# The start-up of a fused attention and feed-forward kernel: one tile of x before the first turn instead of four, first weights in two halves from the staging tile, and the other tiles prepared in ones and twos during the first turns

## The chip, the cores and the metric

The kernel runs on one core of one Trainium2 chip. The metric is the device time of one execution in microseconds; the median of three runs counts. Times inside the execution are microseconds from the start of the profile's span. Engines are named as the profile names them: PE (TensorE), PEld (its weight loads), DVE (VectorE), ACT (ScalarE), POOL (GpSimd), SP (SyncE, which issues the DMAs).

## The reference

One transformer layer on x of shape (2, 1024, 512): x + LN(attention(LN(x))), then x + LN(FFN(LN(x))). Cut to what matters here:

```python
q = hidden_states @ Wq          # 512 -> 32 heads x 128
k = hidden_states @ Wk          # 512 -> 8 heads x 128
v = hidden_states @ Wv
gs = jax.nn.log_sigmoid(g) / GATE_NORM            # g = k
o_lin = gla_scan(softmax(q), softmax(k), v, gs)   # S = S * exp(g_t) + k_t v_t ; o = q_t S
y = sliding_window_attn(rope(q), rope(k), v)      # blocks of 64, each sees itself and the one before
o = (0.5 * y + 0.5 * o_lin).astype(bfloat16) @ Wo
...
dq1, dq2, dq3 = nf4_quant_dequant(w1), nf4_quant_dequant(w2), nf4_quant_dequant(w3)
h = silu(x @ dq1.T) * (x @ dq2.T);  out = h @ dq3.T
```

## The kernel before, in words

The 2048 rows of x are 16 tiles of 128. The attention is 128 **turns**: for each of 8 groups of heads (one key head and its 4 query heads), the 16 tiles. A turn t is pipelined over four turns: on PE it projects k and v of tile t (`project_kv`, 12 matmuls of 256 columns), then does the decays and the turned key of tile t-1 (`decays_and_krT`), the output projection of t-3 (`project_out`), the transposed probabilities and linear-attention scores of t-2, the turned query of t-1 (`turn_q`), the state of t-2, the window scores of t-1, and last projects q of tile t (`project_q`, 12 matmuls of 512 columns). DVE and ACT take each product out of PSUM, POOL (which cannot reach PSUM) adds the two halves of the rotary embedding (`rotate_q`, `rotate_k`), scales the softmaxes and makes low halves of weights (`split_low`). Each engine runs its own list, and semaphores alone tie the lists together. Turns 0 to 15 (`PEEL` = 4 steps of 4 turns) are written out, the next are a hardware loop, so the first turns may hold extra work.

Weights and normalised x are kept as two float16 halves, high and low, so each projection is three matmuls for each of four chunks. The high half is made by ACT (`first_high`, `x_high`, `split_high`), the low half by DVE (`first_low`, `x_low`) or POOL (`split_low`). A tile of x passes: statistics (DVE, `x_statistics`), inverse deviation (ACT, `x_deviation`), shift (DVE, `x_shift`), normalisation (ACT, `normalise_x`), four transposes (PE, `turn_x`), high half (ACT), low half (DVE).

Beside the turns runs the dequantisation of the FFN's weights, 33 pieces, one in four turns ("step"): DVE takes the block maxima (`nf4_blocks`), their reciprocals go through DRAM and come back spread (SP), DVE scales (`nf4_scaled`) and makes 15 threshold steps into `f_s`, POOL adds them up into `f_acc`. `NF4_STEPS_FIRST` and `NF4_STEPS` say which of the 15 lie in which of the four turns. After turn 127 the FFN follows, four groups of four tiles.

Before the first turn the kernel prepares: `load_x(0)` brings four tiles in one DMA, then come the identity and the first weights chunk by chunk, the first into `raw_qkv` and three into the staging tile `f_s`. All four tiles pass the whole chain before `project_kv` of turn 0, which waits for all of x's low halves, all first weights and all constants:

```python
            pe.wait_ge(s["x_lo"], STEP)
            pe.wait_ge(s["consts"], 96)
            pe.wait_ge(s["z_id"], 8)
            turns(pe, turn)
```

In turn 0 ACT and POOL also split the four first chunks of Wo, POOL between `rotate_k(0)` and `rotate_q(0)`.

## Time and profile before

| | us |
|---|---|
| median of three runs | 1845.12 (1844.63 to 1845.48) |
| the profiled execution | 1844.88 |
| its span in the trace | 1843.1 |
| PE busy | 1792.4 (97%) |
| DVE busy | 1449.3 (79%) |
| ACT busy | 1244.2 (68%) |
| POOL busy | 1196.7 (65%) |

The profiled execution's time is 1.8 us over its span, and 0.2 us under the median. A busy time is the sum of an engine's instructions; a high share on PE says that it had work in flight, and the stretches in which it had none stand in the list of waits and in the table by stretches.

### The profile page before, as it was taken

The numbers are of one execution on the slowest core, as the hardware profiler recorded it, in microseconds if no ns is written. First come the engines' busy times: TensorE is split into PE (matmuls) and PEld (weight loads), VectorE is DVE, ScalarE is ACT, GpSimd is POOL, SyncE is SP. The second block draws the span as 40 slices with busy tenths as digits, with TensorE's granted clock in tenths as the row PEclk, the third lists the DMA queues.
The fourth block names the chain that finished last, engine by engine and source line by source line (L and its number), as shares of the span: only waits on it lengthen the run. The fifth ranks groups of instructions, "written<-read, shape, count | busy, mean of one in ns | idle before, by whom it ended". The sixth has DMA issues, their size and how long they took to land.

```text
span 1843.1 us, 40913 instructions
## 1 busy us (share of the span) xinstructions
PE 1792.4 (97%) x10671; PEld 1176.1 (64%) x10671; DVE 1449.3 (79%) x3534; ACT 1244.2 (68%) x4998; POOL 1196.7 (65%) x1164
## 2 busy tenths in 40 slices
PE   4899999999999999999999999999999999999997
PEld 3567677777777677777767777767766645444443
DVE  5999999999999999999999999999999945212212
ACT  5788777777777777777777777777767745212211
POOL 2677777777777777777777777777667646212111
PEclk8999999999999999999999999999999999999999
DMA  6111111111111111111111111110210060000000
GB/s 232 53 36 46 45 52 46 46 47 47 46 44 50 44 44 44 44 49 48 44 44 44 44 45 50 44 44 31 89 31 31 25 204 31 29 1 23 0 23 23
DMA packets 85450, 90.66 MB, mean 49 GB/s; under 512 B 14216, under 2 KB 56456, under 8 KB 85384
## 3 DMA queue, kind: packets, MB, share of 16 engines
q1 hardware_dynamic: 85384, 89.88, 16.0%
q8 instruction: 29, 0.48, 0.1%
q14 instruction: 37, 0.30, 0.1%
HBM read 76.65 MB, written 13.18 MB: 49 GB/s over the span
## 4 chain that ended last, share of the span: by engine, by line
PE 73%; issue 12%; DVE 7%; POOL 4%; ACT 4%; DMA 0%; DVEq 0%; POOLq 0%; ACTq 0%
PE bank L1352 23%; PE bank L1341 10%; PE bank L1381 5%; PE bank L1323 5%; PE bank L1420 5%; PE bank L1399 5%; PE bank L1481 3%; PE bank L1314 3%; PE bank L1409 3%; PE bank L1391 3%; POOL hl L606 2%; PE bank L1499 2%; DVE f_s L1051 2%; PE bank L1402 1%; POOL f_acc L560 1%
## 5 line engine op out<-in xcount | busy, mean ns | idle before, releaser
L560 POOL TENSOR_TENSOR f_acc<-f_acc,f_s 128x513 f32<-128x513 f32 x429 | 493.4, 1150 | 33.0 <-DVE f_s L1058 0.8
L1352 PE MATMUL bank<-wh,xh 128*128 (+2 forms) x1024 | 335.8, 328 | 6.7 <-DVE cumh L1200 6.0
L1352 PE MATMUL bank<-wl,xh 128*128 (+2 forms) x1024 | 335.7, 328 | 0.0
L1352 PE MATMUL bank<-wh,xl 128*128 (+2 forms) x1024 | 335.5, 328 | 0.0
L1051 DVE TENSOR_SCALAR f_s<-f_nrm 128x513 f32<-128x513 f32 x480 | 296.0, 678 | 4.0 <-POOL f_acc L560 0.5
L657 ACT ACTIVATE qe<-bank,nqm 128x128 f32<-128x128 f32 x512 | 180.9, 366 | 108.5 <-DVE qs L913 107.3
L544 POOL TENSOR_TENSOR pr<-pr,rp 128x512 f32<-128x512 f32 x128 | 133.2, 1040 | 135.6 <-DVE rp L984 135.4
L1481 PE MATMUL bank<-xh,w 128*128 (+3 forms) x704 | 218.6, 379 | 1.4 <-ACT sg L839 1.4
L1210 DVE SCALAR_TENSOR_TENSOR hf<-bank,sg 128x512 f32<-128x512 f32 (+1 forms) x44 | 30.3, 689 | 223.1 <-PE bank L1481 207.2
L606 POOL TENSOR_TENSOR hl<-hf,hh 128x512 f16<-128x512 f32 (+1 forms) x44 | 50.9, 1156 | 234.8 <-ACT hh L845 234.8
L1341 PE MATMUL bank<-wh,oT 128*128 (+1 forms) x512 | 194.2, 379 | 2.5 <-DVE xl L1117 2.1
L1341 PE MATMUL bank<-wl,oT 128*128 (+1 forms) x512 | 194.2, 379 | 0.0
L692 ACT ACTIVATE pr<-bank,pmx 128x128 f32<-128x128 f32 x512 | 180.1, 364 | 6.6 <-DVE pmx L977 5.8
L526 POOL TENSOR_TENSOR qc<-qc,qs 128x512 f32<-128x512 f32 x128 | 163.3, 1275 | 18.6 <-DVE qs L913 10.3
L537 POOL TENSOR_TENSOR qe<-qe,rq 128x512 f32<-128x512 f32 x128 | 147.0, 1149 | 0.5 <-DVE rq L972 0.5
L1352 PEld LDWEIGHTS bank<-wh,xl 128*128 (+1 forms) x1024 | 100.5, 98 | 67.3 <-issue 1.4
L1352 PEld LDWEIGHTS bank<-wl,xh 128*128 (+1 forms) x1024 | 100.5, 98 | 66.9 <-issue 1.1
L1352 PEld LDWEIGHTS bank<-wh,xh 128*128 (+1 forms) x1024 | 100.8, 98 | 61.5 <-issue 8.9
L531 POOL TENSOR_TENSOR kc<-kc,ks 128x128 f32<-128x128 f32 x128 | 58.3, 455 | 121.9 <-DVE ks L913 114.7
L1381 PE MATMUL bank<-krT,qrT 128*128 128x128 f32 x1024 | 136.4, 277 | 0.0
L1481 PE MATMUL bank<-xl,w 128*128 (+3 forms) x352 | 133.5, 379 | 0.0
L1399 PE MATMUL bank<-qtT,sr 128*128 128x512 f32 x256 | 131.1, 594 | 0.0
(175 smaller groups left out, 4649.1 us busy)
## 6 DMA issues: line engine op xcount, KB each, us to landing
f_blk<-wa SPq DMA_DIRECT2D x33, 325.0 KB, 2.9
f_raw<-wb SPq DMA_DIRECT2D x33, 256.0 KB, 2.7
dequantised<-f_w SPq DMA_DIRECT2D x33, 256.0 KB, 2.0
w<-dequantised SPq DMA_DIRECT2D x33, 256.0 KB, 4.3
raw_qkv<-wq SPq DMA_DIRECT2D x29, 256.0 KB, 2.5
raw_o<-wo SPq DMA_DIRECT2D x29, 256.0 KB, 2.6
f_recb<-scales SPq DMA_DIRECT2D x99, 64.0 KB, 2.6
f_absb<-scales SPq DMA_DIRECT2D x99, 64.0 KB, 2.6
```

What stands on the lines that cost most here:

```text
L526: nc.gpsimd.tensor_tensor(qc[:, r, :], qc[:, r, :], qs[:, r, :], ALU.add).then_inc(s["qrope_p"], 1)
L537: nc.gpsimd.tensor_tensor(v, v, rq[:, r, :].unsqueeze(2).to_broadcast([P, GRP, P]), ALU.mult).then_inc(s["qn_p"], 1)
L544: nc.gpsimd.tensor_tensor(v, v, rp[:, r, :].unsqueeze(2).to_broadcast([P, GRP, P]), ALU.mult).then_inc(s["pn_p"], 1)
L560: nc.gpsimd.tensor_tensor(in_rows(f_acc[:]), in_rows(f_acc[:]), step_rows(step), ALU.add).then_inc(s["f_ad"], 1)
L657: last = nc.scalar.activation(qe[:, r, h * P:(h + 1) * P], PQ[:, h * P:(h + 1) * P], ACT.Exp, bias=nqm[:, r, h:h + 1], scale=1.0 / WSCALE, ...
L692: last = nc.scalar.activation(pr[:, r, j * P:(j + 1) * P], SC[:, j * P:(j + 1) * P], ACT.Exp, bias=pmx[:, r, j:j + 1], accum_out=psm[:, r, ...
L1051: nc.vector.tensor_scalar(step_rows(k % 8), in_rows(f_nrm[:]), float(BOUND[k]), float(DELTA[k]), ALU.is_gt, ALU.mult).then_inc(s["f_sd"], 1)
L1341: last = nc.tensor.matmul(PW[:], oT[:, t.p % 2, h].rearrange("p b n -> p (b n)"), w[:, sl + h, QW + KVW:WW], start=(h == 0 and k == 0), st ...
L1352: last = nc.tensor.matmul(dst, av, w[:, sl + c, lo:hi], start=(n == 0), stop=(n == 3 * NC - 1))
L1381: last = nc.tensor.matmul(SC[:, j * P:(j + 1) * P], qrT[:, r, b, 2 * hp:2 * hp + 2, :].rearrange("p h n -> p (h n)"), keys, start=False, s ...
L1399: nc.tensor.matmul(PO[:], sr[:, r, :], qtT[:, r].rearrange("p b h n -> p (b h n)"), start=True, stop=False)
L1481: last = nc.tensor.matmul(dst[0:n, :], w12[c][:, ww, "gu".index(kind), d, 0:n], x4, start=(k == 0), stop=(k == 3 * NC - 1))
```

## The change

SP loads tile 0 of x alone, then the identity, then the first weights in two halves of two chunks each, all into the staging tile; then tiles 1 to 3, the constants in another order (`winmask` into `qtT`, `causal` into `pr`), and the loads of tiles 8 to 15 move behind the first piece's reciprocals. Before turn 0 only tile 0 passes the whole chain, and tile 1 as far as its normalisation. Tiles 1, 2 and 3 are turned in turns 0 and 1; the statistics of the others come two tiles at a time in turns 0, 1, 2, 4, 6, 8, 10 in place of four at a time ahead of turn 0 and in turns 2 and 6. The casts of the constants move from ahead of the turns into DVE's turn 0. The first chunks of Wo are split in turns 1 and 2 instead of turn 0. Of the first piece of the dequantisation, turns 1, 2 and 3 make 4, 5 and 6 threshold steps where they made 2, 6 and 7.

```diff
-NF4_STEPS_FIRST = (range(0, 0), range(0, 2), range(2, 8), range(8, 15))
+X_BATCHES = ((0,), (1,), (2, 3), (4, 5), (6, 7), (8, 9), (10, 11), (12, 13), (14, 15))
+X_BATCH_STATS = {2: 4, 4: 5, 6: 6, 8: 7, 10: 8}
+X_BATCH_DEVIATION = {3: 4, 5: 5, 7: 6, 9: 7, 11: 8}
+X_BATCH_SHIFT = {1: 3, 3: 4, 5: 5, 7: 6, 9: 7, 11: 8}
+NF4_STEPS_FIRST = (range(0, 0), range(0, 4), range(4, 9), range(9, 15))
...
-        w_raw = [raw_qkv[:]] + [stage[:, 1536 + 768 * j:2304 + 768 * j] for j in range(NC - 1)]
-        o_raw = [raw_o[:], pa[:, 0, :], pa[:, 1, :], qtT[:, 0].rearrange("p b h n -> p (b h n)")]
+        w_raw = [stage[:, 768 * j:768 * j + 768] for j in range(NC)]
+        win_raw = qtT[:].rearrange("p a b h n -> p (a b h n)")
+        causal_raw = pr[:, 0, :]
+        o_raw = [pa[:, 0, :], pr[:, 1, :], pa[:, 1, :], raw_o[:]]
...
+        early_x = {0: ((1, X1),), 1: ((2, PW), (3, X1))}
...
+            def load_first(half):
+                cs = slice(2 * half, 2 * half + 2)
+                dst = stage[:, 0:NC * (QW + KVW)].rearrange("p (c n) -> p c n", c=NC)[:, cs, :]
+                for part, lo, hi in zip(first_parts, (0, QW, QW + P), (QW, QW + P, QW + KVW)):
+                    sp.dma_start(dst[:, :, lo:hi], part[:, cs, 0, :]).then_inc(w_raw_in[half], 16)
...
                 if c == 0:
                     store_rows(0)
                     load_blocks(1)
                     load_reciprocals(0, 0)
+                    load_x(2)
                     load_maxima(0, 0)
+                    load_x(3)
+                    load_out(0, 1, NC)
...
                 rotate_k(t)
-                if n == 0:
-                    for job in range(NC):
-                        split_low(job, 3)
                 if l1.real():
                     softmax_q(l1)
                     nf4_add(l1)
+                if n == 2:
+                    for job in range(2, NC):
+                        split_low(job, 3)
...
             act.preload_act_table_set("natural_log_exp_and_others")
+            x_deviation(0)
             first_high(0)
+            normalise_x(0)
             first_high(1)
-            x_deviation(0)
-            for t in range(STEP):
-                normalise_x(t)
             first_high(2)
+            x_high(0, X0)
             first_high(3)
-            for t in range(STEP):
-                x_high(t, x_bank[t])
+            x_deviation(1)
+            normalise_x(1)
             turns(act, turn)
...
+                for tile, tb in early_x[n] if n in early_x else ():
+                    x_low(tile, tb)
+                if n == 0:
+                    x_shift(2)
+                    dve.wait_ge(tables, 64)
+                    nc.vector.tensor_copy(identb[:], ident[:]).then_inc(s["z_id"], 1)
+                    nc.vector.tensor_copy(cumh[:], cum).then_inc(s["z_id"], 1)
+                    nc.vector.tensor_copy(win[:].rearrange("p a n -> p (a n)"), win_raw).then_inc(s["z_id"], 1)
...
+                if number(t) == 0:
+                    pe.wait_ge(tables, 64)
+                    pe.wait_ge(s["z_id"], 6)
...
+                if number(t) in range(STEP):
+                    pe.wait_ge(s["x_lo"], number(t) + 1)
...
             pe.wait_ge(s["id_in"], 16)
-            for t in range(STEP):
-                turn_x(t, x_bank[t])
-            pe.wait_ge(s["x_lo"], STEP)
-            pe.wait_ge(s["consts"], 96)
-            pe.wait_ge(s["z_id"], 8)
+            turn_x(0, X0)
             turns(pe, turn)
```

Where instructions move, engine by engine. First SP, from its first DMA (`rows` holds x; `raw_qkv` and `f_s` are the staging tiles of the weights). Before:

```order
L333 DMA rows<-x 128x4x512
L426 DMA ident<-identc 128x128
L336 DMA raw_qkv<-wq 128x512
L337 DMA raw_qkv<-wk 128x128
L338 DMA raw_qkv<-wv 128x128
L336 DMA f_s<-wq 128x512
```

The same place in the changed kernel:

```order
L447 DMA rows<-x 128x512
L448 DMA ident<-identc 128x128
L351 DMA f_s<-wq 128x2x512
L351 DMA f_s<-wk 128x2x128
L351 DMA f_s<-wv 128x2x128
```

A second such half follows, and only then tiles 1 to 3 of x; twelve issues of weights have become six. Next DVE, from its first statistics to the first instruction of turn 0 (`kmx`, the maximum of the keys): before,

```order
L1080 BN_STATS x_st<-rows 128x6 x4
L1083 BN_AGGR x_mv<-x_st 128x2 x4
L1086 TENSOR_SCALAR x_sd<-x_mv 128x4
L1183 SCALAR_TENSOR_TENSOR wl<-raw_qkv,wh 128x768
L1092 SCALAR_TENSOR_TENSOR x_shift<-x_mv,x_rs 128x4
L1183 SCALAR_TENSOR_TENSOR wl<-f_s,wh 128x768
L1117 TENSOR_TENSOR xl<-bank,xh 128x4x128 x4
L1183 SCALAR_TENSOR_TENSOR wl<-f_s,wh 128x768 x2
L1196 CAST identb<-ident 128x128
L1198 CAST win<-f_s 128x1024
L1199 CAST cau<-f_s 128x512
L1200 CAST cumh<-f_s 128x130
```

and in the changed kernel:

```order
L1137 BN_STATS x_st<-rows 128x6
L1140 BN_AGGR x_mv<-x_st 128x2
L1143 TENSOR_SCALAR x_sd<-x_mv 128x1
L1149 SCALAR_TENSOR_TENSOR x_shift<-x_mv,x_rs 128x1
L1254 SCALAR_TENSOR_TENSOR wl<-f_s,wh 128x768 x3
L1175 TENSOR_TENSOR xl<-bank,xh 128x4x128
L1254 SCALAR_TENSOR_TENSOR wl<-f_s,wh 128x768
```

Three of four statistics, three of four low halves of x and all casts have gone from ahead of the last low half of a weight. Last POOL, from `rotate_k` of turn 0 (`kc`) to that of turn 1 (`wl` are low halves of weights, `qc` is the rotated query): before,

```order
L531 TENSOR_TENSOR kc<-kc,ks 128x128
L550 TENSOR_TENSOR wl<-raw_o,wh 128x512
L550 TENSOR_TENSOR wl<-pa,wh 128x512 x2
L550 TENSOR_TENSOR wl<-qtT,wh 128x512
L550 TENSOR_TENSOR wl<-raw_qkv,wh 128x256
L526 TENSOR_TENSOR qc<-qc,qs 128x512
L531 TENSOR_TENSOR kc<-kc,ks 128x128
```

and in the changed kernel the same stretch:

```order
L560 TENSOR_TENSOR kc<-kc,ks 128x128
L555 TENSOR_TENSOR qc<-qc,qs 128x512
L560 TENSOR_TENSOR kc<-kc,ks 128x128
```

Then the changed kernel's POOL in turn 2, to `softmax_p` of tile 1 (`pr`), with the sums of the dequantisation (`f_acc`):

```order
L555 TENSOR_TENSOR qc<-qc,qs 128x512
L579 TENSOR_TENSOR wl<-pa,wh 128x512
L579 TENSOR_TENSOR wl<-pr,wh 128x512
L560 TENSOR_TENSOR kc<-kc,ks 128x128
L566 TENSOR_TENSOR qe<-qe,rq 128x512
L586 TENSOR_TENSOR f_acc<-f_s 128x513
L589 TENSOR_TENSOR f_acc<-f_acc,f_s 128x513 x2
L579 TENSOR_TENSOR wl<-pa,wh 128x512
L579 TENSOR_TENSOR wl<-raw_o,wh 128x512
L573 TENSOR_TENSOR pr<-pr,rp 128x512
```

The rotation of the first query (`qc`) now stands directly behind the first key, and the four low halves of Wo lie in turn 2, two on each side of the first additions.

## Rows read from the trace of the kernel before

**Rows 1.** The page: the span, and one row of DMA issues (KB, median us to landing).

```profile
span 1843.1 us, 40913 instructions
...
f_recb<-scales SPq DMA_DIRECT2D x99, 64.0 KB, 2.6
```

**Rows 2.** Table by stretches: length, busy us of PE, PEld, DVE, ACT, POOL; PEclk, DMA, GB/s.

```profile
20.70:27.70 7.00, 6.31 (x24) 3.07 (x24) 4.50 (x17) 3.49 (x13) 0.45 (x1) 0.67 1.03 377
27.70:43.60 15.90, 10.04 (x47) 6.38 (x48) 7.03 (x20) 12.12 (x43) 9.54 (x10) 0.68 0.27 72
43.60:55.40 11.80, 10.30 (x69) 7.42 (x67) 11.51 (x26) 9.43 (x40) 3.96 (x4) 1.00 0.03 8
55.40:70.30 14.90, 12.25 (x76) 8.26 (x75) 14.62 (x40) 10.22 (x39) 8.70 (x9) 1.00 0.29 86
70.30:83.70 13.40, 12.12 (x75) 8.21 (x74) 11.84 (x31) 9.53 (x41) 12.35 (x13) 1.00 0.09 21
83.70:97.10 13.40, 12.01 (x76) 8.15 (x75) 11.96 (x27) 9.61 (x42) 8.81 (x9) 1.00 0.30 78
108.60:121.90 13.30, 11.78 (x75) 8.19 (x74) 13.09 (x36) 10.31 (x41) 8.66 (x9) 1.00 0.11 31
133.80:213.70 79.90, 79.90 (x512) 57.09 (x511) 75.36 (x183) 65.81 (x274) 58.36 (x59) 1.00 0.17 49
```

**Rows 3.** Waits of PE in the first 60 us: total, times, longest.

```profile
PE bank L1352 <- DVE cumh L1200: 6.0, 1, 6.0
PE bank L1314 <- POOL qc L526: 5.0, 1, 5.0
```

**Rows 4.** Timeline before and into turn 0: start, us, engine, line, operation.

```profile
6.07 2.47 DVE L1080 BATCH_NORM_STATS2 x_st<-rows 128x6 f32<-128x512 f32 x4 [3.93 <-DMA rows<-x]
...
8.71 0.84 ACT L821 ACTIVATE wh<-f_s 128x768 f16<-128x768 f32 x1 [0.29 <-DMA f_s<-wv]
...
10.12 2.94 ACT L732 ACTIVATE xn<-rows,x_shift,x_rs 128x512 f32<-128x512 f32 x4 [0.23 <-DVE x_shift L1092]
...
14.43 2.01 ACT L737 ACTIVATE xh<-bank 128x512 f16<-128x512 f32 x4
15.03 2.48 DVE L1117 TENSOR_TENSOR xl<-bank,xh 128x512 f16<-128x512 f32 x4 [4.07 <-ACT xh L737]
17.43 1.82 DVE L1183 SCALAR_TENSOR_TENSOR wl<-f_s,wh 128x768 f16<-128x768 f32 x2
...
20.24 0.23 DVE L1200 CAST cumh<-f_s 128x130 f16<-128x130 f32 x1
...
23.48 0.29 DVE L918 TENSOR_REDUCE kmx<-bank 128x1 f32<-128x128 f32 x1
```

**Rows 5.** Table by stretches, DMA alone: length, PEclk, share, GB/s.

```profile
2.00:18.00 16.00, 1.00 1.03 358
```

**Rows 6.** Timeline of turns 0 and 1.

```profile
26.43 0.31 ACT L647 ACTIVATE kabs<-kabs 128x128 f32<-128x128 f32 x1
...
28.00 1.15 POOL L550 TENSOR_TENSOR wl<-raw_o,wh 128x512 f16<-128x512 f32 x1 [3.10 <-ACT wh L719]
...
28.75 0.65 DVE L940 TENSOR_REDUCE qmx<-bank 128x4 f32<-128x512 f32 x1
...
29.66 0.63 ACT L719 ACTIVATE wh<-pa 128x512 f16<-128x512 f32 x1
...
33.28 1.26 POOL L526 TENSOR_TENSOR qc<-qc,qs 128x512 f32<-128x512 f32 x1
...
34.60 1.12 PE L1314 MATMUL bank<-ident,qc 128*128 128x128 f32 x4 [5.05 <-POOL qc L526]
...
43.26 0.69 DVE L940 TENSOR_REDUCE qmx<-bank 128x4 f32<-128x512 f32 x1 [2.01 <-PE bank L1352]
```

**Rows 7.** Timeline of turn 3: POOL's additions.

```profile
65.52 7.62 POOL L560 TENSOR_TENSOR f_acc<-f_acc,f_s 128x513 f32<-128x513 f32 x6
```

**Rows 8.** Timeline of turn 3: DVE's threshold steps.

```profile
67.72 3.65 DVE L1051 TENSOR_SCALAR f_s<-f_nrm 128x513 f32<-128x513 f32 x6
```

More of the change, by code:

```diff
@@ L423, in load_w3 @@
                 sp.dma_start(w3[c][:], dq[piece_number(c, 2)]).then_inc(w3_in[c][0], 16)
-            load_x(0)
+            sp.dma_start(rows[:, 0:1, :], x_rows[:, 0:1, :]).then_inc(x_first, 16)
             sp.dma_start(ident[:], identc).then_inc(s["id_in"], 16)
-            for job in range(NC):
-                load_first(job)
-            for dst, src in ((cos[:], cosc), (sin[:], sinc), (stage[:, 0:1024], winmask), (stage[:, 1024:1536], causal),
-                             (cum, cumsum), (keep[:], keepc)):
-                sp.dma_start(dst, src).then_inc(s["consts"], 16)
+            for half in range(2):
+                load_first(half)
+            sp.dma_start(rows[:, 1:STEP, :], x_rows[:, 1:STEP, :]).then_inc(x_in[0], 16)
+            sp.dma_start(cos[:], cosc).then_inc(s["consts"], 16)
+            sp.dma_start(sin[:], sinc).then_inc(s["consts"], 16)
+            sp.dma_start(cum, cumsum).then_inc(tables, 16)
+            sp.dma_start(win_raw, winmask).then_inc(tables, 16)
+            load_blocks(0)
             load_x(1)
+            sp.dma_start(causal_raw, causal).then_inc(tables, 16)
+            sp.dma_start(keep[:], keepc).then_inc(tables, 16)
+            load_qkv(0, 1, NC)
             for job in range(NC):
                 sp.dma_start(o_raw[job], wo_v[job, 0]).then_inc(o_raw_in[job], 16)
-            load_blocks(0)
             load_piece(0)
-            load_x(2)
-            load_x(3)
             for c in range(NC):
-                load_weights(c, 1, NC + c)
+                if c:
+                    load_weights(c, 1, NC + c)
                 if c == 0:
@@ L588, in turn @@
                     residual(n - LAST - 5)
-                if not (isinstance(t.i, int) and t.i >= LATE):
+                if n == 1:
+                    split_low(NC, 0)
+                if n != 0 and not (isinstance(t.i, int) and t.i >= LATE):
                     split_low(t.i + NC, t.p)
@@ L796, in turn @@
                 k_exps(t)
+                if n == 1:
+                    x_deviation(3)
+                for tile, tb in early_x[n] if n in early_x else ():
+                    x_high(tile, tb)
                 if n == 0:
-                    for job in range(NC):
-                        split_high(0, job, 3)
+                    x_deviation(2)
+                    for tile in X_BATCHES[2]:
+                        normalise_x(tile)
                 if x_tile_at(n):
@@ L805, in turn @@
                     nf4_high(t.i - 1)
+                if n == 2:
+                    for job in range(2, NC):
+                        split_high(0, job, 3)
                 if l1.real():
                     p_exps(l1)
-                if not (isinstance(t.i, int) and t.i >= LATE):
+                if n == 1:
+                    split_high(0, NC, 0)
+                if n != 0 and not (isinstance(t.i, int) and t.i >= LATE):
                     split_high(t.i, t.i + NC, t.p)
+                if n == 1:
+                    copy_ktT(l1)
+                    for job in range(2):
+                        split_high(0, job, 3)
                 if n is not None and STEP <= n + 3 < TILES:
@@ L1453, in turn @@
                     turn_x(x_tile_at(n), PW)
+                for tile, tb in early_x[n] if n in early_x else ():
+                    turn_x(tile, tb)
                 if item_at(n):
```

113 lines of the change are left out of this document (67 added, 46 removed).

## The prediction

> **What bounds the kernel now.** I read the table by stretches first. Its edges in [rows 2] are the starts of PE's key projection in turns 0 to 6, then turn 7 to 8 and turns 9 to 16. From turn 9 on PE is busy 79.90 of 79.90 us, at full granted clock: PE sets the pace of a steady turn, and whatever time the start-up gives back is kept, if PE does not wait elsewhere for it. Before that PE is not full. From 20.7 to 97.1 the six rows add up to 63.0 us busy in 76.4: 13.4 us of nothing, and in turns 0 and 1 the granted clock is 0.67 and 0.68, that is partly at 1.2 GHz. The first projection only starts at 20.7. So three things can be won: the start, the holes, the low clock. The list of waits then says what ended the two longest holes [rows 3]: 6.0 us until DVE's cast `cumh`, which is the last thing ahead of turn 0, and 5.0 us until POOL's rotated query.
>
> The timeline shows why the start is late [rows 4]: DVE's four statistics, ACT's four normalisations (2.94), four high halves (2.01) and DVE's four low halves (2.48) all stand ahead of the last weights' low halves (until 19.2), then the casts until 20.5. The loads are not slow: 358 GB/s over 16 us [rows 5].
>
> **The change, part by part.**
>
> *The start.* SP now loads 1.11 MB before the first half of the weights is complete and 1.90 MB before the second. Before, 1.90 MB was also what stood ahead of the weight chunk that ACT took up at 8.71 [rows 4], so the second half lands at 8.7, the first about 6.3 (0.79 MB less at 358 GB/s is 2.2 us). Tile 0 lands before 4. ACT: high half of chunk 0 at 6.3 to 7.1 (0.84), normalise tile 0 to 7.9 (2.94/4), chunk 1 to 8.7, chunk 2 to 9.5, high half of x to 10.1 (2.01/4), chunk 3 to 10.9. DVE: low halves (1.82/2 each) of chunks 0 to 2 end at 10.6, x's low half (2.48/4) at 11.2, chunk 3 at 12.2. PE starts the key projection at 12.2 in place of 20.7: 8.5 us earlier. The six issues in place of twelve change nothing, the queue was full either way.
>
> *Turn 0.* The key's maximum follows 2.76 us behind the projection's start, as before (20.7 to 23.48), so 15.0. DVE's key products, and behind them two more statistics (1.2 and small ones), hide under ACT's chain, which ended 3.26 after the maximum (26.43 and 0.31, [rows 6]): 18.2. Then DVE: the decays, three instructions as wide as the maximum (0.29 each), 0.9; low half of tile 1, 0.6; shift 0.2; three casts, 1.1 (before, from the end of the last low half at 19.25 to 20.5 for four, the `causal` cast among them): 21.0. These 1.9 us are added work on the path. The casts wait for all four tables; 5.7 MB stand ahead of the last, at 358 GB/s from 2 us that is 17.9, some 19 with its completion, so 2 us of cover. Then the query: before, its maximum began at 28.75, 0.65; with the two rotary products, as wide as it, the query takes 1.9. Now 21.0 to 22.9. POOL began the rotation only at 33.28 [rows 6], since four low halves of Wo (1.15 each, 4.6 in all) and a part of the next weights stood in front. They are gone from there, so it starts at 22.9: 10.4 us earlier. Where they go is priced under turn 2.
>
> *Turn 1.* From POOL's rotation to the next query maximum before: 33.28 to 43.26, 10.0 us, with PE at the low clock for most of it. Into this stretch the change puts eight transposes of x (0.9 at the full clock, twice that at the low one), DVE's statistics of two tiles (1.4) and two low halves (1.3). DVE's own part of these 10 us is about 5 (7.03 busy in the whole 15.9 of the second row of [rows 2]), so 2.7 more fit. At 2.4 GHz the 12 query matmuls of 512 columns take 2.6, at 1.2 twice that. Ends: 8.5 us (all at full clock) and 11.0 (low, with the transposes). I take 9.3: maximum at 32.2, 11.1 us earlier. Behind it DVE does query 1.9, `gla_q` 0.6, scaling 0.9 and four threshold steps where there were two (3.65/6 = 0.61 each, [rows 8]): 5.8, so 1.2 is given back; turn 2's key maximum comes at 38.0, 9.9 earlier than before.
>
> The scaling needs the block reciprocals back from DRAM. DVE makes them at 24; the scaling comes at 34.7. Before, it stood some 17 us behind them (from just ahead of 28.75 to 2.4 after 43.26). Nothing shows the trip to be shorter than that, so the price lies between 0 and 6 us. I take 0: one landing is 2.6 us [rows 1], two of them and nine issues fit into 10.7.
>
> *Turn 2.* ACT takes two chunks of Wo at the end of turn 1 and two in turn 2, each two instructions of 0.63 [rows 6]: 2.5 and 2.5. The first pair stands ahead of the query's exponentials, on which DVE, the window scores and the next projection wait. Bounds: 0 (before, ACT waited for DVE there) and 2.5. I take 1.3. POOL carries four low halves (4.6) and three additions where it had one (7.62/6 = 1.27 each, [rows 7]): 7.1 us more in a turn in which it was busy 3.96 and 8.70 us in stretches of 11.8 and 14.9 [rows 2], so most of it fills idle time; I take 0.8 as late. DVE has two tiles of statistics in place of four (1.2 less) and five steps in place of six (0.6 less), which gives 1.8 back. 9.9 - 1.3 - 0.8 + 1.8 = 9.6: turn 3's key projection on PE at 55.4 less 9.6, 45.8.
>
> *Turns 3 to 5.* In the rows from 55.4 to 97.1 PE loses 1.3 to 2.7 us a turn, and DVE (14.62 of 14.90) and POOL (12.35 of 13.40) are the full ones in turn. The change takes one step and one addition out of each of turns 3 and 4: 0.6 on DVE, 1.27 on POOL, each time. It adds one pair's statistics to turn 4 (1.4). I give 2 x 1.3 from POOL in these three turns: turn 6 starts at 84.9 in place of 97.1, **12.2 us** earlier.
>
> *Turns 6 to 11.* Before, four statistics in turn 6 cost PE 1.5 us in turn 7 (11.78 of 13.30). Now two tiles each lie in turns 6, 8 and 10. DVE is busy 75.36 us in seven steady turns, 10.8 each, and a pair makes it 12.2 against PE's 11.5: 0.7 over, and made good in the turn behind. I take 0.4 won in turn 7 and 0.4 lost after. From there nothing differs.
>
> *The sum.* 8.5 (start) + 1.9 (turn 0) + 0.7 (turn 1) - 1.2 + 1.8 - 1.3 - 0.8 (turns 1 and 2) + 2.6 (turns 3 to 5) + 0 = 12.2 us. The profiled execution took 1844.88, 1.8 over its span [rows 1] and 0.24 under the median of the runs. 1844.9 - 12.2 = **1832.7**; for the median I say 1832.8.
>
> **A rule against the change.** The rows show full rate with loads of 64 and 256 KB in the queue. The Trainium skill, "DMA: Bandwidth & Descriptors", section on bandwidth, says that a load should be at least 1 MiB for 75% of peak, and gives 138 GB/s at 64 KB. By it the four 128 KB loads of keys and values would run some 2.4 us later than I count, an estimate, and the time would be 1835.2. The trace does not agree so far: its 64 KB loads lie in a stretch at 358 GB/s.
>
> **The rivals.**
> - *The clock and ACT hold turn 1 and 2* (0.13). PE starts earlier, but stands between its pieces until about 35, and stays at the low clock: turn 1's stretch takes 11.0 and not 9.3, and ACT's whole 2.5 shows. Gain 12.2 - 1.7 - 1.2 = 9.3: 1835.6, range to 1838. For it speaks the 0.68 in the second of [rows 2]; against it, less standing than before. "TensorE: Matmul & The Clock Gate" in the Trainium skill, Part 1, says the throttled state is the default and activity releases it; the rows from 43.6 on, all 1.00, agree.
> - *PE catches up more* (0.10). The holes in turns 3 to 5 close, as POOL has less to add: another 1 to 3 us, 1830.5.
> - *The reciprocals come late* (0.05). DVE stands at the scaling with everything queued behind: up to 6.3 us lost, 1839.
> - *The small loads do not stream* (0.03). If each of the four 128 KB loads took a landing of 2.6 us by itself, 10.4 in place of 1.5, the start is 9 us later and only the rest is won: 1841.7, within 0.2%.
> - *DVE pays for all that was moved* (0.03). Statistics, low halves and casts moved into turns 0 and 1 are 5.9 us; if all of it lay on the path and nothing came from POOL, 8.5 - 5.9 = 2.6: 1842.3, no change.
> - *Slower* (0.03): the steady turns lose their step. DVE has 0.6 us of room per turn (75.36 of 79.90 over seven). If the new order of arrival leaves one wait per turn in the loop, the 112 turns from 16 on multiply it: it decides from 0.11 us a turn, and at 0.2 the time is 1855. Against it: before, PE fell into a turn without waits from turn 9 on, out of a rough start.
>
> **How the numbers follow.** The likeliest case (0.63) spans 1831 to 1834.5. About 0.2% (3.7 us) is what a measurement of this kernel can tell from no change. Faster: 0.63 + 0.13 + 0.10 + 0.05 = 0.91; same 0.06; slower 0.03. The range from 1829.5 to 1838 takes in the likeliest, the catching up and the clock case, and leaves out the rest.
>
> **What would show it.** PE's first key projection at 12 (right if 11.5 to 13); POOL's first rotation of a query at 23; the second query maximum at 32; turn 3's projection at 46, turn 6's at 85, turn 16's some 12 us before 213.7. In the list of waits, 6.0 on `cumh` and 5.0 on `qc` are gone, with about 3 us left for the latter. The granted clock of turns 0 and 1 tells the first rival; a wait of DVE for `f_recb` the third; a wait of DVE or PE for `winmask`, `causal` or `keepc` would say that the tables' cover of 2 us did not hold. The prediction is wrong if turn 6 is on time but a later row shows PE idle.

## The result and the profile after

The changed kernel took 1838.94 us (median of 7 runs, 1836.43 to 1839.42) against 1844.63 for the kernel before on the same chip: ratio 0.9967, 95% interval 0.9957 to 0.9977. It is faster by 5.7 us, where 12.2 were forecast; the time lies above the range. The profiled execution took 1836.43, the fastest of the seven, so its rows show some 2.5 us more gain than the median.

PE's list of waits in the first 60 us after (us in total, times, longest), against [rows 3]:

```profile
PE bank L1361 <- ACT xn L774: 8.8, 1, 8.8
PE bank L1421 <- DVE wl L1254: 3.6, 1, 3.6
PE bank L1383 <- POOL qc L555: 2.8, 2, 2.2
```

The 6.0 on `cumh` is gone and the 5.0 on `qc` is 2.8, as forecast. The timeline of the start and of the first queries, against [rows 4, 6]:

```profile
7.07 0.84 ACT L878 ACTIVATE wh<-f_s 128x768 f16<-128x768 f32 x1 [2.19 <-DMA f_s<-wv]
...
9.90 0.84 ACT L878 ACTIVATE wh<-f_s 128x768 f16<-128x768 f32 x1 [0.56 <-DMA f_s<-wv]
...
12.32 0.95 DVE L1254 SCALAR_TENSOR_TENSOR wl<-f_s,wh 128x768 f16<-128x768 f32 x1
13.42 0.37 PE L1421 MATMUL bank<-wh,xh 128*128 128x256 f16 x1 [3.57 <-DVE wl L1254]
...
21.10 0.22 DVE L1226 CAST cumh<-f_s 128x130 f16<-128x130 f32 x1
21.84 0.68 DVE L997 TENSOR_REDUCE qmx<-bank 128x4 f32<-128x512 f32 x1
...
23.79 1.26 POOL L555 TENSOR_TENSOR qc<-qc,qs 128x512 f32<-128x512 f32 x1 [6.10 <-DVE qs L970]
```

PE's first key projection starts at 13.42 (12.2 forecast, and outside the 11.5 to 13 that was to count as right), the first query's rotation at 23.79 (22.9 forecast, 33.28 before). Then the table by stretches, its edges again the starts of PE's key projection: turns 2 to 3, 6 to 7, 7 to 8, and so on to turn 12, against [rows 2]:

```profile
31.70:44.90 13.20, 10.71 (x69) 7.33 (x67) 11.86 (x30) 12.88 (x43) 12.75 (x13) 1.00 0.58 183
...
84.50:96.80 12.30, 12.09 (x75) 8.13 (x74) 11.86 (x32) 10.24 (x42) 9.41 (x9) 1.00 0.10 34
96.80:110.10 13.30, 12.32 (x76) 8.34 (x75) 11.94 (x30) 9.45 (x42) 9.64 (x10) 1.00 0.11 31
110.10:121.60 11.50, 11.50 (x76) 8.23 (x75) 10.55 (x29) 10.21 (x43) 9.83 (x10) 1.00 0.09 25
121.60:134.50 12.90, 11.77 (x75) 8.17 (x74) 12.62 (x30) 9.74 (x42) 5.68 (x6) 1.00 0.27 76
134.50:146.90 12.40, 12.18 (x75) 8.19 (x74) 11.95 (x32) 10.33 (x42) 9.41 (x9) 1.00 0.13 35
146.90:160.10 13.20, 12.22 (x75) 8.29 (x74) 11.84 (x30) 9.35 (x41) 9.57 (x10) 1.00 0.11 30
```

Turn 3 starts at 44.9 (45.8 forecast) and turn 6 at 84.5 (84.9 forecast), 12.6 us ahead of before. But five of the next six turns are longer than 11.5. Turn 12 starts at 160.1, and in the kernel before at 168.4: 8.3 are left. Before, turn 7 alone was long (13.30), and turn 8 a little (11.9). So 4.3 us are lost in turns 6 to 11, where the forecast counted nothing.

The same three marks follow for the experiments: the start of PE's key projection in turns 3, 6 and 12 in the profiled execution of each, in us, and the difference of the last two. The median and the ratio are those of the runs. The profile of the changed kernel is its fastest execution, with full clock in turns 1 and 2; most of the others had the low clock there (below), so its turns 3 and 6 compare with theirs only with that in mind. The stretch from 6 to 12 is not touched by it, save in e_fours.

| kernel | median | ratio (95%) | turn 3 | turn 6 | turn 12 | 6 to 12 |
|---|---|---|---|---|---|---|
| before | 1844.63 | 1 | 55.4 | 97.1 | 168.4 | 71.35 |
| changed | 1838.94 | 0.9967 (0.9957-0.9977) | 44.9 | 84.5 | 160.1 | 75.66 |
| e_beforepairs | 1846.68 | 1.0013 (1.0004-1.0022) | 53.8 | 93.3 | 170.0 | 76.79 |
| e_statsend | 1836.50 | 0.9953 (0.9940-0.9967) | 49.1 | 86.2 | 160.0 | 73.84 |
| e_fours | 1839.18 | 0.9971 (0.9959-0.9982) | 47.8 | 89.0 | 163.4 | 74.42 |
| e_place | 1834.21 | 0.9940 (0.9927-0.9954) | 49.0 | 86.7 | 158.0 | 71.31 |
| e_quarter | 1838.69 | 0.9968 (0.9955-0.9980) | 48.2 | 87.1 | 162.5 | 75.41 |
| e_nosd | 1838.50 | 0.9963 (0.9950-0.9977) | 47.6 | 86.7 | 162.2 | 75.52 |
| e_quarter_nosd | 1835.54 | 0.9953 (0.9939-0.9966) | 48.0 | 86.4 | 159.2 | 72.78 |
| e_sdlate | 1840.79 | 0.9978 (0.9969-0.9987) | 47.7 | 87.5 | 163.8 | 76.29 |
| e_quarter_sdlate | 1838.31 | 0.9962 (0.9948-0.9975) | 48.1 | 87.6 | 161.5 | 73.84 |
| e_gapfill | 1837.05 | 0.9962 (0.9948-0.9975) | 46.1 | 84.3 | 159.9 | 75.63 |
| e_end_gap | 1833.71 | 0.9940 (0.9926-0.9954) | 46.9 | 83.5 | 157.4 | 73.87 |
| e_place_gap | 1832.77 | 0.9939 (0.9926-0.9953) | 45.9 | 85.1 | 156.5 | 71.32 |
| e_place_warm | 1833.34 | 0.9942 (0.9928-0.9955) | 45.9 | 85.2 | 156.5 | 71.30 |
| e_place_gap_nosd | 1833.06 | 0.9937 (0.9924-0.9951) | 46.4 | 85.7 | 156.9 | 71.25 |
| e_chunks | 1840.61 | 0.9978 (0.9969-0.9987) | 47.6 | 87.7 | 163.4 | 75.66 |
| e_oldsteps | 1840.15 | 0.9972 (0.9961-0.9983) | 49.1 | 89.3 | 164.7 | 75.35 |
| e_wo0 | 1844.74 | 0.9999 (0.9990-1.0008) | 53.6 | 92.1 | 167.9 | 75.73 |
| e_before_wo | 1841.61 | 0.9985 (0.9976-0.9994) | 51.8 | 92.5 | 163.9 | 71.38 |

### The profile page after: what moved, and what is told of

Its sections match the earlier page's. It is cut to its first block, busy times and chain, and to the rows that moved or that the text cites. A ratio compares the mean times of both kernels' runs of the same rounds, so it can differ in the third digit from the quotient of the medians.

```text
span 1834.6 us, 40931 instructions
## 1 busy us (share of the span) xinstructions
PE 1790.3 (98%) x10670; PEld 1173.5 (64%) x10671; DVE 1449.1 (79%) x3544; ACT 1245.8 (68%) x5008; POOL 1199.2 (65%) x1164
## 4 chain that ended last, share of the span: by engine, by line
PE 70%; issue 13%; DVE 8%; ACT 6%; POOL 2%; DMA 0%; DVEq 0%; SPq 0%; POOLq 0%; ACTq 0%
PE bank L1421 22%; PE bank L1410 10%; PE bank L1452 5%; PE bank L1392 5%; PE bank L1493 5%; PE bank L1472 5%; PE bank L1552 4%; PE bank L1383 3%; PE bank L1482 3%; PE bank L1464 3%; DVE f_s L1108 2%; POOL hl L641 2%; PE bank L1570 2%; ACT qe L693 1%; PE bank L1475 1%
```

## Experiments: where the statistics stand

**e_beforepairs**: the kernel before, with tiles 8 to 15 in pairs.

```diff
-                if n in (2, 6):
-                    x_statistics({2: 2, 6: 3}[n])
...
+                if n in (4, 6, 8, 10):
+                    x_statistics({4: 2, 6: 3, 8: 4, 10: 5}[n])
```

> The kernel before, with one part of the change alone: tiles 8 to 15 get their statistics in pairs in turns 4, 6, 8 and 10, placed ahead of the threshold steps, in place of four at a time at the end of turns 2 and 6. Theory A: 3 to 4.5 us lost in turns 4 to 12, a little won in turns 2 and 7, so slower than the kernel before by 1.5 to 4 us, 1846 to 1848.5. Rival (spreading costs nothing, the loss after turn 6 comes from arriving earlier): 1844.6 within 0.7.

2.1 us slower than before, with turns 6 to 12 at 76.79 against 71.35. The loss comes with the pairs, without the new start. The profile shows turn 6 reached 3.8 us earlier, since turn 2's four statistics are gone, and all of it and more lost again.

**e_statsend**: the changed kernel, with the pairs of `X_BATCH_STATS` at the end of DVE's turn.

```diff
-                if n in X_BATCH_STATS:
-                    x_statistics(X_BATCH_STATS[n])
...
                     nc.vector.tensor_copy(cau[:], causal_raw).then_inc(causal_d, 1)
+                if n in X_BATCH_STATS:
+                    x_statistics(X_BATCH_STATS[n])
```

> The changed kernel, but each later pair of statistics stands at the end of DVE's turn, behind the query's work, instead of ahead of the threshold steps. Theory D (the place in the turn costs, because the statistics delay the query's products and the turned scores of the same turn): the waits of PE for qtT and pr in turns 6, 10 and 11 go, 1.5 to 3 us less than the changed kernel, 1836 to 1837.5. Rival A (the sum on DVE in turns 8 and 10 costs, not the place): under 0.7 us of change, with the wait only moved to the next turn's kt.

2.4 us less; 1.8 of it in turns 6 to 12. PE's waits from 84 to 165 us, in the changed kernel and then in this one:

```profile
PE bank L1392 <- DVE qtT L1017: 1.6, 4, 0.6
PE bank L1475 <- DVE kt L1009: 1.1, 1, 1.1
PE bank L1464 <- POOL pr L573: 0.8, 2, 0.4
```

```profile
PE bank L1475 <- DVE kt L1009: 1.8, 3, 1.1
PE bank L1392 <- DVE qtT L1017: 0.5, 2, 0.2
```

In the middle of a turn the statistics stand ahead of the query's work (`qtT`), for which PE waits; at its end most of that wait and the one for `pr` are gone, and 0.7 of it comes back as waits for the next turn's `kt`.

**e_fours**: fewer and larger batches in the middle of turns 4 and 6.

```diff
-X_BATCHES = ((0,), (1,), (2, 3), (4, 5), (6, 7), (8, 9), (10, 11), (12, 13), (14, 15))
-X_BATCH_STATS = {2: 4, 4: 5, 6: 6, 8: 7, 10: 8}
+X_BATCHES = ((0,), (1,), (2, 3), (4, 5), (6, 7), (8, 9, 10, 11), (12, 13, 14, 15))
+X_BATCH_STATS = {2: 4, 4: 5, 6: 6}
...
```

> The changed kernel, but tiles 8 to 15 get their statistics four at a time in turns 4 and 6 and none in turns 8 and 10. Theory A (the pairs in turns 8 and 10 make DVE late for PE, 3.9 us of the excess between turns 9 and 12 in the changed kernel's trace): PE's projections from turn 9 to 12 lie 11.5 us apart again, some of it is paid in turns 4 to 7, and the time falls by 1.5 to 3.5 us against the changed kernel, to 1835.5 to 1837.5. Rival B (all of the shortfall is the start and the granted clock of the first turns): no change, 1838.9. Rival C (DVE's total alone decides, wherever it lies): no change, the holes only move to turns 4 to 7.

No change: turns from 8 on ran at 11.53, but what the later pairs had cost was lost before: turn 6 comes at 89.0, and turn 7 takes 15.9 us, with the clock low in a part of it (0.79 from 107 to 110 us, 0.65 from 110 to 113). Since the clock fell in turn 7, where the changed kernel's did not, the run does not tell the three theories apart.

**e_place**: the changed kernel, statistics where before had them: tiles 4 to 7 in turn 1, 8 to 11 and 12 to 15 by four at the end of turns 2 and 6.

```diff
+X_BATCHES = ((0,), (1,), (2, 3), (4, 5, 6, 7), (8, 9, 10, 11), (12, 13, 14, 15))
+X_BATCH_STATS = {2: 4, 6: 5}
...
             load_piece(0)
+            load_x(2)
...
-                if n in X_BATCH_STATS:
-                    x_statistics(X_BATCH_STATS[n])
...
                     nc.vector.tensor_copy(cau[:], causal_raw).then_inc(causal_d, 1)
+                if n in X_BATCH_STATS:
+                    x_statistics(X_BATCH_STATS[n])
```

> The changed kernel with the statistics where the kernel before has them: tiles 4 to 7 in turn 1, 8 to 11 at the end of turn 2 (their load ahead of the reciprocals), 12 to 15 at the end of turn 6, four at a time. Theory G (what counts is how much preparation lies behind turn 4, where DVE is the full engine; in turns 1 and 2 PE stands anyway): turns 4 to 12 lose 3 us less, turns 1 and 2 lose 1 to 2 of it, 1836.5 to 1838. Theory C (DVE's total alone): 1838.9. If the earlier turns have no room either: up to 1840.

4.7 us less than the changed kernel, and turns 6 to 12 take 71.31, what they took before. The whole loss of 4.3 hangs on how the statistics are spread: from turn 4 on four tiles in place of eight, in one batch in place of four, and at the end of a turn. The place alone is worth 1.8 of it (e_statsend); amount and number of batches no run separates. At 11.53 us a turn, six turns are 69.2: four tiles in one batch cost 2.1 us over that, six tiles in three pairs 6.5.

## Experiments: what a small instruction of DVE waits for

In the changed kernel x's shift, two numbers in each partition, lasts 0.81 us in turn 5. From the timeline:

```profile
82.02 1.28 POOL L586 TENSOR_TENSOR f_acc<-f_s 128x513 f32<-128x513 f32 x1 [2.27 <-DVE f_dq L1123]
82.50 0.81 DVE L1149 SCALAR_TENSOR_TENSOR x_shift<-x_mv,x_rs 128x2 f32<-128x2 f32 x1
```

POOL's addition ends at 83.30, the shift at 83.31. The group's mean in turns 6 to 11 is 0.39. `x_sd` (the deviation's first step, epsilon added to two variances) lasts 0.17 in turns 6, 8 and 10: it comes when POOL's addition is about to end or has ended. Turn 6:

```profile
95.36 1.15 POOL L589 TENSOR_TENSOR f_acc<-f_acc,f_s 128x513 f32<-128x513 f32 x1
96.37 0.17 DVE L1143 TENSOR_SCALAR x_sd<-x_mv 128x2 f32<-128x2 f32 x1
```

The next kernels ask what such an instruction costs.

**e_quarter**: statistics of tiles 8 to 15 over 128 of 512 columns; the other three quarters of the sum are left out, so the normalisation of these tiles is another.

```diff
-                    nc.vector.bn_stats(st[:, t, :], rows[:, t, :]).then_inc(sst, 1)
+                    nc.vector.bn_stats(st[:, t, :], rows[:, t, 0:P] if kind == "x" and t >= 8 else rows[:, t, :]).then_inc(sst, 1)
```

> The changed kernel, but the statistics of tiles 8 to 15 read only the first 128 of 512 columns, so three quarters of that sum are left out (0.43 us less on DVE for each tile, 2.6 us in turns 6, 8 and 10 and 0.9 in turn 4). Theory A (DVE's time in these turns is what PE waits for): the time falls by 2 to 3.5 us, to 1835.4 to 1837. Rival (the order and the semaphores of the batches cost, not their time): under 0.7 us.

No change, though each pair's statistics fell from 1.28 to 0.48 us. The timeline of turn 6 shows where the saving went:

```profile
96.69 2.44 POOL L589 TENSOR_TENSOR f_acc<-f_acc,f_s 128x513 f32<-128x513 f32 x2
97.46 0.48 DVE L1137 BATCH_NORM_STATS2 x_st<-rows 128x6 f32<-128x128 f32 x2
97.86 0.30 DVE L1140 BATCH_NORM_AGGREGATE x_mv<-x_st 128x2 f32<-128x6 f32 x2
98.19 0.96 DVE L1143 TENSOR_SCALAR x_sd<-x_mv 128x2 f32<-128x2 f32 x1
99.07 2.46 DVE L1108 TENSOR_SCALAR f_s<-f_nrm 128x513 f32<-128x513 f32 x4
```

`x_sd` now comes while POOL adds, and ends with it (99.15 and 99.13): 0.96 in place of 0.17, just what was saved. In turns 8 and 10 it takes 0.71 and 0.97. So the three pairs save 2.4 us and `x_sd` takes 2.1 of it back, and turns 6 to 12 fall by 0.25.

The Trainium skill, "SBUF — State Buffer", section "SBUF: two separate sides", says that DVE and GpSimd share one pair of ports as an exclusive lock, held for a whole instruction, and that a DVE operation takes it in a 2-port mode, or, against a GpSimd operation that reads SBUF, with two SBUF inputs. The rows agree in this: `x_shift`, with two SBUF inputs, and `x_sd` do not end before POOL's instruction. That `x_sd`, with one input, ran in a 2-port mode is not shown. Not every DVE instruction is tied: the statistics (0.48) and their aggregation (0.30) in the rows above run while POOL adds, and so do the threshold steps, at 0.61 each beside POOL's six additions [rows 7, 8].

**e_sdlate** and **e_quarter_sdlate**: `x_sd` alone moved to the end of the turn, with full and with quarter statistics.

```diff
+                if kind == "x" and 6 <= tiles[0]:
+                    return
                 nc.vector.tensor_scalar(sd[:, ts], mv[:, ts, 1], eps, None, ALU.add).then_inc(svar, 1)
...
+                if n in X_BATCH_STATS:
+                    late_deviation(X_BATCH_STATS[n])
```

> The changed kernel, but the small addition behind each later pair of statistics (x_sd) stands at the end of DVE's turn; the statistics stay where they are. Theory J (a small DVE instruction with operands in SBUF alone does not finish before the POOL addition in flight, so it ties DVE to POOL; x_sd took 0.17 us in the changed kernel's trace where it met the end of an addition, 0.7 to 0.97 with the statistics cut to a quarter): here little changes, 1838.0 to 1839, since x_sd already met the ends. Rival K (the place of the whole batch decides): 1838.9, and the gain of the run with everything at the end comes from the statistics' 1.2 us ahead of the query's work.

> As before, with the statistics of tiles 8 to 15 cut to a quarter too (three quarters of that sum left out). Theory J: what the cut saves on DVE is no longer given back at x_sd, so the time is 2 to 3 us under the same kernel without the cut, 1835.5 to 1837. Rival L (DVE's time in turns 6, 8 and 10 does not bind at all): no difference, 1838.5 to 1839.

The first came out 1.9 us slower, which I had not expected. At its new place `x_sd` meets another instruction of POOL, the query's rotation. The timeline of turn 6:

```profile
104.44 1.27 POOL L555 TENSOR_TENSOR qc<-qc,qs 128x512 f32<-128x512 f32 x1
104.88 0.85 DVE L1151 TENSOR_SCALAR x_sd<-x_mv 128x2 f32<-128x2 f32 x1
```

The same happens in turn 10 (0.86), and `x_shift` in turns 7 and 11 lasts 0.94 where it was 0.17 and 0.18 in the changed kernel; turns 6 to 12 are 0.6 longer, and turn 12 takes 12.28 for 11.53. That these four make up all of the 1.9 is not shown. Between these two kernels the quarter does pay: 2.5 us; turns 6 to 12 fall from 76.29 to 73.84. That is the first theory's 2 to 3, from a base 1.9 us higher than it reckoned with.

**e_nosd** and **e_quarter_nosd**: `x_sd` of tiles 4 to 15 left out, ScalarE's logarithm adds epsilon; the second with the quarter statistics too.

```diff
-                inverse_deviation("x", s["x_var"], s["x_ln"], s["x_rs"], slice(tiles[0], tiles[-1] + 1), b + 1)
...
+                nc.scalar.activation(stats["x"][2][:, ts], stats["x"][1][:, ts, 1], ACT.Ln,
+                                     bias=epst[:]).then_inc(s["x_ln"], 1)
...
+                if kind == "x" and 4 <= tiles[0]:
+                    return
                 nc.vector.tensor_scalar(sd[:, ts], mv[:, ts, 1], eps, None, ALU.add).then_inc(svar, 1)
```

> The changed kernel, where the small VectorE instruction that adds epsilon to the variances (x_sd, 128x2) is left out for tiles 4 to 15 and ScalarE's logarithm adds epsilon as its bias instead: five VectorE instructions of two numbers per partition are gone, at the same places. Theory A (VectorE's small instruction stands until GpSimd's addition in flight ends, 0.7 to 1.0 us each): some 3 to 4 us of VectorE's time go, and 1.5 to 3 us of the whole: 1836 to 1837.5. Theory B (they cost their own 0.15 us): 5 x 0.15 = 0.75 us at most, so 1838.2 to 1839, no change.

> The changed kernel with both edits: statistics of tiles 8 to 15 over 128 of 512 columns (the rest is left out of the computation), and x_sd left out, with epsilon added by ScalarE. The quarter of the statistics alone changed nothing (1838.7) and x_sd left out alone nothing (1838.5). In the profile of the first, x_sd lasts 0.7 to 1.0 us in turns 6 to 10, in the changed kernel 0.17. Theory A (the small instruction stands until GpSimd's addition in flight ends, and so ate the saving): now the saving of 0.97 us in each of four pairs comes out, 2 to 3 us less: 1836 to 1837. Theory B (these turns are not bound by VectorE at all): 1838.5 again.

The first gave nothing (turns 6 to 12 at 75.52): the first theory priced `x_sd` at 0.7 to 1.0, but in the changed kernel it meets at most the last 0.15 us of an addition in turns 6, 8 and 10 and lasts 0.17. The second settles it: the quarter that alone gave nothing gives 3 us (1838.5 to 1835.5) once `x_sd` is not there to stand still, and turns 6 to 12 fall from 75.66 in the changed kernel to 72.78. That is 2.9, and DVE's work is shorter by 0.80 in the statistics and 0.17 in `x_sd` for each of three pairs, 2.9 too. So DVE's time in these turns is paid nearly in full, and what it saves is lost where a small instruction runs into POOL.

## Experiments: the clock in turns 1 and 2

**e_gapfill**: 16 additional transposes of the identity in turn 1, behind PE's key projection and decays; nothing reads them.

```diff
+            def dummies(count):
+                for _ in range(count):
+                    nc.tensor.transpose(PW[:, 0:P], ident[:], ident[:])
...
                     decays_and_krT(l1)
+                if n == 1:
+                    dummies(16)
```

> The changed kernel with 16 transposes of the identity into a free PSUM bank, in the hole of PE in turn 1 where it waits for the rotated query; nothing reads them. Theory E (most executions lose 2.5 us because the granted clock falls for one stretch in turns 1 and 2, the profiled one at 1836.4 being one in which it did not): every run has the mean granted clock 0.998 and takes 1836 to 1837. Rival F (the spread between the executions has another cause): clock and time as the changed kernel, 1838.9 with 0.996.

1.9 us less, for work that does nothing (1.91 us of PE, in a hole of 2.2). The table by stretches shows the clock first in the profiled (fastest) execution of the changed kernel, then in that of e_statsend, which has the same instructions up to there:

```profile
25.00:28.60 3.60, 2.50 (x21) 2.47 (x23) 3.53 (x14) 3.47 (x17) 1.51 (x3) 1.00 0.30 65
28.60:32.00 3.40, 3.40 (x22) 1.98 (x21) 2.90 (x10) 3.34 (x15) 0.44 (x1) 1.00 0.35 110
```

```profile
25.00:28.60 3.60, 2.78 (x12) 2.32 (x13) 3.12 (x13) 3.28 (x16) 1.45 (x2) 0.54 0.31 90
28.60:32.00 3.40, 3.40 (x15) 2.45 (x14) 2.74 (x7) 2.28 (x10) 0.00 (x0) 0.50 0.26 75
```

At 0.50, that is 1.2 GHz, PE gets through 15 matmuls in the second stretch in place of 22, and turn 2 starts at 34.46 in place of 31.66. PE had stood 2.2 us for `qc` just before. Whether the clock falls differs between executions of one kernel: of seven of the changed kernel one has a mean granted clock of 0.998 and takes 1836.43, six have 0.996 and take 1838.2 to 1839.4; e_sdlate took 1840.8 at 0.996 and 1838.2 and 1838.4 at 0.998. With the hole filled all five have 0.997 or 0.998 and take 1836.1 to 1837.8. That is 1.9 of the 2.5: in e_gapfill's profile the clock falls in turn 2 in its place (0.81 from 35.4 to 42.4 us).

**e_end_gap**, **e_place_gap**: this edit with e_statsend's and with e_place's.

> The changed kernel with the later pairs of statistics at the end of DVE's turn and the 16 transposes in PE's hole in turn 1. If the two findings are independent their gains add: 1838.9 - 2.4 - 1.9 = 1834.6, between 1833.8 and 1835.5. If the statistics at the end only helped in executions with a low clock, 1836.5.

> The statistics where the kernel before has them, and the 16 transposes in PE's hole in turn 1. The gains of the two add if they are independent: 1834.2 - 1.9 = 1832.3, between 1831.5 and 1833. If in that kernel DVE bounds turns 1 to 3 whatever PE's clock: 1834.2.

5.2 and 6.2 us less than the changed kernel, where the single gains add up to 4.3 and 6.6. So they add nearly, the first pair to a little more than its sum (0.1 below its range), the second to a little less. e_place_gap, 1832.77, has the lowest median here and beats both kernels, with interval 0.9926 to 0.9953 against before; in its profile the granted clock is 1.00 from 18 to 60 us.

**e_place_warm**: the same with 8 transposes ahead of tile 0's and 7 behind them.

> The same with 8 more transposes of the identity ahead of tile 0's and 7 more between these and the first projection. If they raise the granted clock before the first projection, it takes 1.3 us in place of 2.5 and the first key maximum comes 1.2 earlier: 1831, between 1830.5 and 1832. If the clock rises no earlier, or DVE and ACT do not follow, as the run without them.

**e_place_gap_nosd**: e_place_gap without `x_sd`.

> The best kernel so far (statistics four at a time at the places of before, 16 additional transposes in turn 1's hole, 1832.8 us) with the same edit: three instructions x_sd (tiles 4 to 7, 8 to 11, 12 to 15) left out. Theory A: in this kernel the additions of POOL are in flight at the end of a turn too, but turn 1's and turn 2's places are covered by other waits: 0 to 1 us less, 1832.0 to 1832.8. Theory B: no change, 1832.8.

Neither changed anything beyond e_place_gap. In e_place_warm each of the twelve matmuls of the first key projection still lasts some 0.4 us, as without the additional transposes; only the query projection behind it has them at 0.38 from 16.45 us on, where e_place_gap's are still at 0.63, and turn 1 starts no earlier (21.03 for 20.96).

## Experiments: the parts of the start

**e_chunks**: twelve loads of 256 and 64 KB in place of the six.

```diff
-                for part, lo, hi in zip(first_parts, (0, QW, QW + P), (QW, QW + P, QW + KVW)):
-                    sp.dma_start(dst[:, :, lo:hi], part[:, cs, 0, :]).then_inc(w_raw_in[half], 16)
+                for job in (2 * half, 2 * half + 1):
+                    for v, lo, hi in ((wq_v, 0, QW), (wk_v, QW, QW + P), (wv_v, QW + P, QW + KVW)):
+                        sp.dma_start(w_raw[job][:, lo:hi], v[job, 0]).then_inc(w_raw_in[job], 16)
```

> The changed kernel with the first weights loaded chunk by chunk in twelve issues (256, 64 and 64 KB) instead of six. Theory H (the larger pieces of two chunks keep the first halves from ACT until 7.07): the first chunk lands near 6 us, the last still near 9.9, the first projection is at 13.0 to 13.4 and the time within 0.5 of 1838.9. Rival (small loads stream badly, so twelve are slower than six): the last lands after 10.5, the first projection after 14 and the time over 1839.5.

1.7 us slower: the first projection came at 12.81, 0.6 earlier, but tile 1, behind six more issues, made turn 1 start at 22.0 in place of 21.0. Neither theory holds whole: ACT takes up the first chunk at 6.55 (7.07 in the changed kernel), but the last only at 10.76, and the projection is earlier and the time longer than the first theory said.

**e_wo0**: the first chunks of Wo split in turn 0 again.

```diff
-                if n == 2:
-                    for job in range(2):
-                        split_low(job, 3)
                 rotate_k(t)
+                if n == 0:
+                    for job in range(NC):
+                        split_low(job, 3)
...
```

> The changed kernel with the four first chunks of Wo split in turn 0 as before (GpSimd's four low halves of 1.15 us between the rotations of key and query, ScalarE's eight instructions in turn 0). By the prediction the query's rotation then begins about 4.6 us later and turn 1 with it, but ScalarE's 1.3 and GpSimd's 0.8 us of turn 2 come back: 2 to 3 us longer, 1841 to 1842. Rival: turns 2 to 5 absorb it, as the hole of turn 1 is made good there: under 1 us, 1839 to 1840.

The whole gain is gone: 1844.74, twice what I expected. PE's waits in its first 60 us:

```profile
PE bank L1377 <- POOL qc L555: 7.0, 1, 7.0
PE bank L1415 <- DVE wl L1248: 3.0, 1, 3.0
PE bank L1469 <- DVE kt L1003: 2.7, 1, 2.7
```

The rotation comes at 28.20 in place of 23.79, as expected (4.4 us), but PE stands 7.0 for it, and its granted clock is then 0.50 from 28.6 to 35.4 us. Turn 2 starts at 38.97, 7.3 later than in the changed kernel's profile with full clock there, and 4.5 later than in e_statsend's, with the low one. Turns 2 to 5 made nothing good.

**e_before_wo**: the kernel before with this part alone.

> The kernel before with one part of the change alone: the four first chunks of Wo are split in turns 1 and 2 instead of turn 0 (two on ScalarE behind turn 1, two in turn 2, the same on GpSimd in turn 2, their load of the next chunk behind the first reciprocals). Start, casts, statistics and threshold steps stay as before. Theory A (the split in turn 0 is worth 5.8 us by itself, as taking it back from the changed kernel said): GpSimd's rotation of the first query comes 4 to 5 us earlier, 1839 to 1841. Theory B (it is worth that only where the rest of the change has emptied turn 0, since before the casts and PE's low clock stand behind it): 1 to 3 us less, 1841.5 to 1843.5.

3.0 us less, in the second theory's range; the rotation comes at 30.74, 2.5 earlier than before and not 4 to 5. The list of waits has the cast as before, and of the 5.0 on `qc` less than half:

```profile
PE bank L1366 <- DVE cumh L1214: 6.2, 1, 6.2
PE bank L1328 <- POOL qc L532: 2.4, 1, 2.4
```

So by the medians the move of Wo is worth 3.0 alone and 5.8 with the rest, and the rest nothing without it. The marks in the table say where the rest went. It is not lost in PE's wait for the first query: e_wo0 starts turn 2 at 38.97, 4.6 us ahead of before (43.61), and turn 6 at 92.1, 4.9 ahead. Then it loses 4.4 of them in turns 6 to 12 to the pairs. Up to turn 6 the two parts nearly add: Wo alone is 4.5 ahead there (92.5), the rest 4.9, and both together 10 to 10.4 in the profiles with the low clock in turns 1 and 2 (e_quarter 87.1, e_nosd 86.7), 12.6 in the one without.

**e_oldsteps**: `NF4_STEPS_FIRST` as before (2, 6, 7 steps).

> The changed kernel with the threshold steps of the first piece as before: 2, 6 and 7 in turns 1, 2 and 3 in place of 4, 5 and 6. By the prediction the new split costs 1.2 us in turn 1, wins 0.6 in turn 2 and part of 2.6 behind it, so taking it back leaves the time the same or 1 us longer: 1839 to 1840. Rival: the additions of POOL in turn 3 are then one more again, and hold turns 3 and 4: 1 to 2 us longer, 1840 to 1841. Second rival: no part in it, 1838.9.

1840.15, 1.2 us slower: at the low end of the first rival's range and just over the prediction's, and, since its interval overlaps the changed kernel's, not surely more than none.

## Why the prediction was wrong, step by step

*The start, 8.5: 7.3 came; a size was off.* ACT took up the halves at 7.07 and 9.90, not 6.3 and 8.7. The table by stretches of DMA, the changed kernel first, then the kernel before:

```profile
2.00:10.00 8.00, 1.09 (x4) 0.72 (x4) 2.84 (x8) 2.81 (x7) 0.00 (x0) 1.00 0.94 295
```

```profile
2.00:10.00 8.00, 0.00 (x0) 0.00 (x0) 4.02 (x12) 2.02 (x5) 0.00 (x0) 1.00 1.02 336
```

I took the mean of 16 us [rows 5] for a stretch of 8 with other loads in front. "The queue was full either way" did not hold: the mean busy share of the DMA engines is 0.94 here for 1.02, and with twelve smaller loads in place of six (e_chunks) the rate is 249 GB/s at a share of 0.88. Whether it is the size of the loads or SP's time for issuing them, 0.4 to 0.5 us each, no run separates. The rule on small loads in the Trainium skill, "DMA: Bandwidth & Descriptors", section "Bandwidth", gave 2.4 us, an estimate, where I had none; the start came 1.2 late, so the trace agrees with its direction and with half its size.

*Turns 0 and 1, +1.9, +0.7 and -1.2: +2.2, +2.4 and -0.4 came, in the profiled execution.* The query's rotation is at 23.79, 0.9 late like the start, but the second query maximum at 31.40 (32.2 forecast) and turn 2's key maximum at 36.87 (38.0 forecast; 9.9 before the 48.28 of before would have been 38.4). Turn 1's stretch took 7.6 us, less than the 8.5 that I had as its lower end, with the clock at 1.00. In the profiles with the low clock it took 9.0 to 10.4, around the 9.3 that I took. So that the late start is made good by turn 3 is luck of this one execution. e_wo0 shows that the 10.4 of the rotation rest on the move of Wo, as the step said: 4.4 us of POOL's work at this place cost 5.8, the low clock behind it included.

*Turn 2, +1.8, -1.3, -0.8, and turns 3 to 5, +2.6: near, in sum.* Turn 2 gave back 0.9 for 0.3, and turns 3 to 5 won 2.1. Turn 6 came at 84.45 for 84.9.

*Turns 6 to 11, 0: this step failed, and it cost 4.3 us.* The prediction called the pairs "0.7 over, and made good in the turn behind". Nothing is made good: turns 6 to 12 took 75.66 for 71.35. What the runs showed in its place: six tiles' statistics stand there for four (e_place, with four at the end of turn 6: 71.31); they stand ahead of the query's work (e_statsend: 1.8 of the 4.3); and DVE's time there counts nearly one for one (e_quarter_nosd), so that DVE's room of 0.6 us a turn is none for the turn in which the pair stands. The kernel before with the pairs alone loses even more (e_beforepairs: 76.79), so it does not come from arriving earlier. The rows have the same size: three pairs at 1.75 us (1.28, 0.30 and 0.17) and three shifts of 1.2 together are 6.4, and the six turns took 6.5 over 11.53 each. The prediction had the sign of its doubt written down: it is wrong "if turn 6 is on time but a later row shows PE idle".

*The first rival came true in part beside it.* The clock's fall in turns 1 and 2 costs about 2.5 us in most executions, so the median lies that much over the profile; filling the hole took 1.9 back. I had given it 0.13 as a case of its own, as a clock that stays low; it is full at first and falls in turn 1. Both together are the miss: the other steps missed by amounts that nearly cancel (-1.2, +0.3, +1.7, +0.8, -0.6 and -0.5 in the order above; turn 6 came 0.4 earlier than forecast), and 12.2 + 0.4 - 4.3 - 2.5 = 5.8, for 5.7 measured. With both taken out the kernel takes 1832.77 (e_place_gap), the forecast's figure; since it is reached over steps that cancel, it supports the two causes, and not each term of the sum. The late reciprocals, DVE paying for all, and a step lost in the steady turns did not come: from turn 12 to 16 both kernels take 45.2 us.

## What to carry to other kernels

Work that is moved into turns in which the next engine is at 94% is not free because the mean has room: price it at its full length, and put it behind what others wait for. When a part that is taken back takes the whole gain with it, look where the rest went before saying that it was worth nothing: here 4.9 us won in the first six turns and 4.4 lost in the next six came out as no change. And where a small hole in PE's work lets its clock fall, the gain of the whole change can shrink by a few us in some executions and not in others, so a profile of one execution is read beside the median.
